# Block-sparse attention: window maxima of the later two heads behind the other heads' fine maxima, first selection ahead of all window maxima, and less work in the first block

### What is the reference?

```
q, k, v   = x @ w_qkv                        # 1024 tokens
ck, cv    = mlp(blocks of 16 keys / values)  # 63 compressed blocks and one memory slot
csim      = q . ck * scale, causal by block  -> c_out = softmax(csim) @ cv
imp       = softmax(mean over 4 query heads of csim)
sel       = the 8 best blocks of imp, plus the token's own block
fsim      = rope(q) . rope(k) in the chosen blocks  -> f_out = softmax(fsim) @ v
ssim      = rope(q) . rope(k) in a window of 64     -> s_out = softmax(ssim) @ v
out       = g0 * c_out + g1 * f_out + g2 * s_out,   g = sigmoid(x @ w_gate + b_gate)
x         = x + out @ w_out
```

### What was edited?

1. `round_work`: for r >= 1 the order of a round's items becomes win 0, win 1, comp, comp, imp, first half of the fine items (heads 0 and 1), win 2, win 3, second half of the fine items. `win` 2 is due no earlier than 11 units into the round (`WIN_AT`) in place of 6.
2. `make_plan`: for round 0 the whole selection stands ahead of all four `win`.
3. The gates' addition and reciprocal leave the first block; they become four `gate` items (two token tiles of 8 heads each, 128x192), the first at the head of the second block, the others in rounds 1, 3 and 5. GpSimd's output waits for them.
4. First block's end: SP no longer waits for `write_queries(2)` and `(3)`, and `load_keys(1)` leaves it. `split` is allocated last, so that the second block's buffers don't overlie it while it is still read.
5. SP in the second block: `max_rows(0)` comes ahead of window keys 1 and of the second half of round 1's queries; `load_seen(2)` and `load_compressed(2)` go behind `bias_rows(1)` and `comp_max_rows(1)`; `load_keys(1)` stands ahead of the round loop, and its wait is at r = 2.

```diff
@@ project_a: allocation
-        split = m.sb("p1_split", [P, 4, 6, GRP], BF16)
...
+        split = m.sb("p1_split", [P, 4, 6, GRP], BF16)
@@ project_a: SP
                 write_queries(2)
-                load_keys(sp, S, A, 1)
                 write_queries(3)
                 sp.wait_ge(s_vs, 32)
                 sp.wait_ge(A["s_cmp"], 16 * 6)
                 sp.wait_ge(A["s_vc"], 16 * 2)
-                for i in range(1, 4):
-                    sp.wait_ge(A["s_qd"][i], 32)
+                sp.wait_ge(A["s_qd"][1], 32)
@@ project_a: VectorE
-                g = GT[:].rearrange("p u t c -> p (u t c)")
-                ve.wait_ge(s_gate, 1)
-                nc.vector.tensor_scalar(g, g, 1.0, None, ALU.add).then_inc(s_gate, 1)
-                ve.wait_ge(s_gate, 2)
-                nc.vector.reciprocal(g, g).then_inc(s_gate, 1)
@@ round_work
-    seq = []
     wins = [(1.25, "win", v, i) for i in range(SLOTS)] if v < ROUNDS else []
-    if w < ROUNDS:
-        seq += wins[:2] + [(1.25, "comp", w, 0), (1.25, "comp", w, 1), (1.5, "imp", w, 0)] + wins[2:]
-    else:
-        seq += wins
-    if v < ROUNDS:
-        seq += [(0.15 + n * ng * P * (t + 1) / 960.0, "fine", v, i)
-                for i, (u, t, g, ng, n) in enumerate(fine_items(v // 2))]
-    return seq
+    comps = [(1.25, "comp", w, 0), (1.25, "comp", w, 1), (1.5, "imp", w, 0)] if w < ROUNDS else []
+    fine = [(0.15 + n * ng * P * (t + 1) / 960.0, "fine", v, i)
+            for i, (u, t, g, ng, n) in enumerate(fine_items(v // 2))] if v < ROUNDS else []
+    if r <= 0:
+        return wins[:2] + comps + wins[2:] + fine
+    half = len(fine) // 2
+    return wins[:2] + comps + fine[:half] + wins[2:] + fine[half:]
@@ make_plan
-    first = [(1.25, "comp", 0, 0), (1.25, "comp", 0, 1), (1.5, "imp", 0, 0), (1.25, "win", 0, 0)]
-    first = with_selection(first + [(1.25, "win", 0, i) for i in (1, 2, 3)], 0, 8)
+    first = [(1.25, "comp", 0, 0), (1.25, "comp", 0, 1), (1.5, "imp", 0, 0)]
+    first += [(SEL_COST.get(step, 0.18), "sel", 0, step) for step in SEL_STEPS[2:]] + [(0, "select", 0, 0)]
+    first += [(1.25, "win", 0, i) for i in range(SLOTS)]
...
-            at = max(lo + (hi - lo) * done / total, STEP_AT[SLOTS * r] + 6 if r and (tag, i) == ("win", 2) else at)
+            at = max(lo + (hi - lo) * done / total, STEP_AT[SLOTS * r] + WIN_AT if r and (tag, i) == ("win", 2) else at)
...
+    plan.append((-210, "gate", 0, 0))
+    plan += [(STEP_AT[SLOTS * (2 * T - 1)] + 12, "gate", T, 0) for T in range(1, QT // 2)]
@@ attention_a: SP, ahead of the round loop
                 load_queries(sp, S, A, 1, 0)
-                load_queries(sp, S, A, 1, 1)
+                max_rows(0)
                 window_key_rows(1)
                 load_window_keys(sp, A, 1)
-                load_seen(sp, I, A, 2)
-                load_compressed(sp, S, A, 2)
-                max_rows(0)
+                load_queries(sp, S, A, 1, 1)
                 bias_rows(1, 0)
                 bias_rows(1, 1)
                 comp_max_rows(1)
+                load_seen(sp, I, A, 2)
+                load_compressed(sp, S, A, 2)
                 window_key_rows(2)
-                sp.wait_ge(A["s_k"][1], 16 * 6)
+                sp.wait_ge(A["s_qd"][2], 32)
+                sp.wait_ge(A["s_qd"][3], 32)
+                load_keys(sp, S, A, 1)
@@ attention_a: SP, in the round loop
+                        if r == 2:
+                            sp.wait_ge(A["s_k"][1], 16 * 6)
                         load_window_keys(sp, A, r + 2)
@@ attention_a: VectorE and GpSimd
+                def gates(T):
+
+                    g = G["GT"][:, :, 2 * T:2 * T + 2, :].rearrange("p u t c -> p u (t c)")
+                    nc.vector.tensor_scalar(g, g, 1.0, None, ALU.add).then_inc(s_gate, 1)
+                    ve.wait_ge(s_gate, 2 * T + 1)
+                    nc.vector.reciprocal(g, g).then_inc(s_gate, 1)
...
+                    po.wait_ge(s_gate, 2 * T + 2)
```

More of the change, by code:

```diff
@@ L681 @@
 SEL_COST = {"esum": 0.65, "above": 0.15, "kept": 0.15, "sought": 0.15, "sel": 0.4}
-LAG, LAG_TRI, COLS_AT, OUT_AT, AHEAD = 3, 4, 0.3, 3.4, 9
+LAG, LAG_TRI, COLS_AT, OUT_AT, AHEAD, WIN_AT = 3, 4, 0.3, 3.4, 9, 11
 ROWS_USED = ("rcp",)
@@ L865, in attention_a @@
         s_rcp = sems("a_out_reciprocals")
+        s_gate = sems("a_gates_ready")
         sel = Steps(sems("a_selection_steps"), SEL_STEPS)
@@ L1379, in _ @@
                         reciprocals(x)
+                    elif tag == "gate":
+                        gates(x)
                     elif tag == "tsum":
```

### What did one profiled run look like?

How to read it: one execution, slowest core, us unless ns; L and a number is a source line. 1 busy time by engine, 2 the same in 40 slices (tenths; PEclk the granted TensorE clock), 3 DMA queues, 4 the chain that set the end, 5 groups by cost and what they waited for, 6 DMA issues and landing times. The chain is left out here.

```text
span 876.0 us, 19377 instructions; the slowest of 8 cores (859.5 to 876.0 us)
## 1 busy us (share of the span) xinstructions
PE 656.3 (75%) x6432; PEld 362.9 (41%) x6432; DVE 476.1 (54%) x927; ACT 376.8 (43%) x712; POOL 159.0 (18%) x413
## 2 busy tenths in 40 slices
PE   2952538666599798799699699898456479998768
PEld 2422325434355444356344344344243334453246
DVE  3673648368377387576488377010135487674042
ACT  1240104413446356364356377776214026566611
POOL 0062003214323232132122122242200000000000
PEclk9975568868789899799799799999678679999979
DMA  6686386141232501420202200000431210300000
GB/s 172 144 174 153 73 150 167 34 88 32 34 57 34 85 1 34 84 33 3 43 1 33 33 2 2 4 2 2 102 76 43 66 43 1 84 2 2 2 0 25
DMA packets 54258, 46.45 MB, mean 53 GB/s; under 512 B 11919, under 2 KB 49431, under 8 KB 53523
## 3 DMA queue, kind: packets, MB, share of 16 engines
q1 hardware_dynamic: 54099, 45.18, 24.6%
q0 software_dynamic: 64, 0.03, 0.1%
HBM read 32.86 MB, written 5.77 MB: 44 GB/s over the span
## 5 line engine op out<-in xcount | busy, mean ns | idle before, releaser
L1196 ACT ACTIVATE A_probs<-A_psum 128x512 f32<-128x512 f32 x384 | 214.7, 598 | 201.8 <-PE A_psum L986 198.5
L1283 DVE TENSOR_REDUCE A_max<-A_psum 128x1 f32<-128x768 f32 (+6 forms) x172 | 175.5, 1044 | 44.7 <-PE A_psum L986 43.1
L986 PE MATMUL A_psum<-A_K,A_Q 112*128 112x512 bf16 (+3 forms) x384 | 102.2, 361 | 26.4 <-DVE A_max L1283 14.6
L986 PE MATMUL A_psum<-A_Q,A_K 114*128 114x512 bf16 x288 | 103.6, 401 | 17.7 <-ACT A_probs L1196 12.4
L2477 DVE TENSOR_REDUCE B_max<-B_psum 128x1 f32<-128x512 f32 x128 | 80.9, 684 | 23.2 <-PE B_psum L2325 22.3
L2459 ACT ACTIVATE B_probs<-B_psum 128x512 f32<-128x512 f32 x128 | 72.0, 596 | 44.4 <-PE B_psum L2325 43.8
L986 PE MATMUL A_psum<-A_probs,Vf 128*32 128x256 f32 (+1 forms) x1280 | 83.9, 383 | 1.7 <-ACT A_probs L1196 1.2
L1270 DVE TENSOR_REDUCE A_max<-A_psum 128x8 f32<-128x1024 f32 x32 | 38.9, 1221 | 77.8 <-PE A_psum L986 76.9
L1425 POOL TENSOR_SCALAR_AFFINE_SELECT A_probs<-A_probs 128x256 f32<-128x256 f32 (+1 forms) x96 | 46.4, 485 | 128.0 <-ACT A_probs L1196 111.5
L986 PE MATMUL A_psum<-A_KW,A_Q 112*64 112x128 bf16 x512 | 28.0, 278 | 41.7 <-DMA A_Q<-qd 35.5
L986 PEld LDWEIGHTS A_psum<-A_K,A_Q 112*128 112x128 bf16 x384 | 29.9, 102 | 66.7 <-issue 57.5
(11 more groups left out here) (293 smaller groups left out, 1014.0 us busy)
## 6 DMA issues: line engine op xcount, KB each, us to landing
A_Qc<-in_qc_rows SPq DMA_DIRECT2D x8, 512.0 KB
A_Q<-A_biasT SPq DMA_DIRECT2D x32, 128.0 KB, 4.4
qd<-p_split SPq DMA_DIRECT2D x8, 384.0 KB, 4.7
A_Q<-qd SPq DMA_DIRECT2D x16, 192.0 KB
B_Dk<-in_b_dk SPq DMA_DIRECT2D x8, 384.0 KB
A_Q<-qd SPq DMA_DIRECT2D x16, 128.0 KB
A_Qc<-qd SPq DMA_DIRECT2D x8, 192.0 KB
A_KW<-A_K SPq DMA_DIRECT2D x12, 120.0 KB, 4.0
```

Of the source, the lines that this page charges most:

```text
L986: return nc.tensor.matmul(out, stationary, moving, start=start, stop=True, skip_group_check=True)
L1196: nc.scalar.activation(probs[:, e % NP, :], src, ACT.Exp, scale=SCALE_A).then_inc(s_ar, 1)
L1283: op = nc.vector.reduce_max(dst, src, AX)
```

### How long did it take before?

| | |
|---|---|
| time, median of 3 runs | 877.47 us (874.16 to 878.42) |
| the profiled execution's own time | 877.68 us |
| its span on the slowest core (core 3) | 876.0 us |
| spans of the 8 cores | 859.5 to 876.0 us |
| TensorE busy | 656.3 us, 75% |
| VectorE busy | 476.1 us, 54% |
| ACT busy | 376.8 us, 43% |
| second block: first score exponential to last | 130.7 to 615.5 us |

### Faster or slower?

Change in run time: -4.4%.

The changed kernel takes 836.8 us (median of 4 runs, 834.82 to 842.75) against 876.55 us (874.16 to 878.42) for the kernel before, a ratio of 0.9559 with a 95% interval of 0.9505 to 0.9614: 4.4% faster. The forecast was 835. In some executions of these kernels the cores of one die run at a lower clock and the time is some per cent longer; times and ratios here are of the executions without that. The profiled execution is the one of 834.82 us, span 833.1 us on core 3; the spans of the cores are 824.9 to 833.1 us.

A forecast was written before the change was run, and what follows sets the result against it. TensorE was taken to set the rounds' pace, held by query-transfer waits and the half clock behind them: 877.7 - 23.3 (waits) - 19.8 (half-clock work) + 0 + 0 + 0 = 834.6, forecast 835 us, range 817 to 856.

The forecast's parts named there:

- Term 1: Rounds 1 to 6: TensorE's six waits for query transfers ahead of `win` 2 go, 23.3 us gained.
- Term 2: Six stretches behind those waits: TensorE's 49.45 us of work at half clock shrinks by 0.4, 19.8 us gained.
- Term 3: Fine items held by VectorE's reductions: at most 10.5 us to gain by spreading, 18.4 us to lose, taken as zero.
- End of the first block: SP no longer awaits the last write, so the second block begins near 73.4, 7.2 us earlier.
- SP's new order: Second block's head: the 7.6 us gained ahead are spent before `comp` (2, 0), which runs at 131.9; zero gain.
- the bound of 9.9 us: Head of the second block: transfers for `comp` (2, 0) landing in 9.9 us, which would lose 5.5 us.
- the bound of 5.5: Head of the second block: at most 5.5 us to gain or lose from SP's reordered issues.
- Three gates beside TensorE's work: Rounds 1, 3 and 5: later gates, some 1.4 us each on VectorE, stand beside TensorE's work and cost nothing.
- A: Rounds: the waits go but TensorE's clock keeps falling to 1.2 GHz; 854.4 us, chance 0.16.
- B: More comes: the held 10.5 us as well, and 5.5 us at the block's head; 818.6 us, chance 0.16.
- C: Slower: 80 fine items brought forward hold TensorE 1.0 us each, deciding from 0.54 us; 915 us, chance 0.05.
- D: `win` 2 waits at its new place as long as before; 877 us, chance 0.05.

The follow-up runs named there:

- due-time kernel: The kernel before with only `win` 2 due no earlier than 11 units into a round in place of 6, item order kept: 871.91 us, ratio 0.9927.
- the profiled pair: The changed kernel with SP's previous order ahead of the round loop, without and with the gates back in the first block: 821.25 us and 813.38 us.
- the new order alone: The kernel before with only the new order of a round's items and 11 units for `win` 2: 825.56 us, ratio 0.9411.
- the last of the table: The changed kernel with only the gates' addition and reciprocal back at the end of the first block: 828.49 us, ratio 0.9415.

### Why was the prediction right, and which of its steps were not?

The time is right to 2 us, but by two misses that cancel, which is luck: rounds 1 to 6 gave 52.9 us where the sum had 43.1, and the head of the block lost 9.8 us where it had zero. Of the signs it named, rounds 2 to 6 were to be 6 to 9 us shorter each; they are 7.6, 6.4, 10.0, 10.4 and 10.9 us shorter. One reading ahead of it was loose too: not every round had a slice at 6 or 7 tenths, round 3's lowest reads 8.

- **Term 1, the six waits, 23.3 us.** They are gone as said: 12.7 us in 2, from 35.5 in 8. What their removal is worth depends on the crowd behind them. The due-time kernel took away 18.3 us and gained some 7, as the same crowd still stood there. With the items spread, 13 us of kept waits cost 18.5 us in rounds 2 to 6.
- **Term 2, work at half clock, 19.8 us.** The size holds: TensorE's busy time in the rounds fell by 23.2 us. The cause named was the wait; in the due-time kernel the clock fell in the crowd of all six rounds, in two of them with no wait for a transfer ahead. The wait is a cause as well, but alone it holds the clock down for less long. Here the sum by the Trainium skill ("TensorE: Matmul & The Clock Gate", Terms), 30.4 us for this term, is further from the 23.2 us measured than the one by rows.
- **Term 3, crowding, put at zero. This step failed.** It was a sum of 10.5 us to gain and 18.4 to lose. The loss did not come: VectorE's holds of this kind fell to 12.4 us in 26, though 80 items stand in new places, and those behind window maxima, which the sum did not count, fell from 12.6 us to 1.7. The gain came: idle time fell 29.7 us, 6.4 more than the waits' 23.3, with the new wait of round 1 already taken off. And crowding was a cause of term 2: without the crowd, and with 15 of the 23.3 us of waits kept, TensorE is busy 20.7 us less than before (299.3 against 320.0), and 43 of the 53 us are gained.
- **The later `win` 2 in round 1: not in the sum.** The forecast asked only what hides the transfer. In round 1 `win` 2 and 3 had themselves hidden the wait for the selection rows; behind it they leave TensorE 3.83 us idle and the clock at half, some 5 us (50.9 against 45.4).
- **End of the first block, -7.2 us.** Measured -6.2 (80.60 to 74.41), and the row turn that ended at 119.36 ends at 112.69, forecast 111.8. With SP's old order 6 us of it reach the end.
- **SP's new order, spent again: zero. Mis-sized.** The place was right, a wait ahead of `comp` (2, 0), but its transfers, issued from 124.05 to 128.75, land 7.2 us after the last, not 4.4, and `comp` (2, 0) runs at 135.99, not 131.9. That is inside the bound of 9.9 us. What was left out is what comes next: `values` of round 0 stand behind it, then a hole of 4.86 us in TensorE, and `win` (2, 0) waits its 6.6 us all the same, so that the head lost 9.8 us in place of 0, beyond the bound of 5.5. The hole is not all of it: cores 0, 1, 2 and 6 of the changed kernel have none, and their round 1 begins 7.2 to 9.8 us later as well.
- **Three gates beside TensorE's work: nothing. Wrong.** They cost 4.4 us by the two steps of the profiled pair, and moving all four back gave 8 us by medians (821.25 to 813.38). The cover named was VectorE's idle share of round 6, an average; two reductions that free TensorE's banks stand right beside the gate, and there VectorE has no idle time.
- **The rivals.** A (854.4, the clock does not return) is refuted: rounds 4 to 7 read 1.00. The rule behind it in the Trainium skill ("TensorE: Matmul & The Clock Gate", A second HAM failure mode), clock lost to brief stops between groups of matmuls over PSUM banks, is not borne out for stops like round 5's (3.79 us idle in 55.20, clock 1.00); in the crowds, with TensorE busy 0.98 of 4.00 us, a loss of this form is seen. B came half: idle time fell by 6.4 us more than the waits, of its 10.5, but the head's 5.5 us came with the other sign. C would need 0.54 us of new holding an item; all holds together are 14.1 us, half of those before. D would have left the 35.5 us of waits.

### What carries over to other kernels?

When a stretch reads half clock behind a wait, look at the work that follows too: small TensorE items that each wait for VectorE's reduction of the one before, with nothing between them, hold TensorE and the clock by themselves. Spread them between independent work first, then move the wait. An item that is moved may have been the cover of another wait: look at what it leaves behind, round by round, since one due time need not suit all. And a small VectorE item, here 2.2 us, is not free because the engine is idle 40% of a stretch: put it where no bank waits behind it, or keep it in an earlier block that ends later anyway. A load moved behind the urgent ones needs its own first use checked, since everything behind that use in the engine's order moves with it.

### What did the runs show of the hardware?

In the changed kernel TensorE stands still for 4.86 us between two groups of `values`, and the profile names no releaser for it ("issue"). The stretch around it, changed kernel:

```profile
146.00:150.00 4.00, 0.00 (x0) 0.00 (x0) 3.09 (x12) 0.00 (x0) 0.37 (x1) 0.76 1.03 242
```

TensorE and ACT do nothing for 4 us while the 16 DMA engines are full (share 1.03) and move 242 GB/s of weights. Such holes stood in other kernels as well: 6.81 us in that of the new order alone, at 140 to 147 us, and in the last of the table 4.51 us, ahead of this group:

```profile
256.04 0.31 PE L988 MATMUL A_psum<-A_probs,Va 128*32 128x64 f32 x5 [4.51 <-issue]
```

In that last one the DMA engines are busy only 0.28 of the time, so full DMA engines are not what all the holes have in common. What they do have in common is a transfer of DMA queue 8. The page of the changed kernel lists this queue as "instruction":

```profile
q8 instruction: 56, 0.92, 0.5%
```

Its transfers are of 16 KB and stand some 10 us apart in this block. Over all eight cores of all the kernels here, TensorE has 25 such holes of over 2.5 us between 120 and 620 us, and each ends 2.3 to 3.4 us after the start of one of these transfers: the three above 2.7, 2.8 and 2.5 us after it. So TensorE waiting for its own instructions would fit. No run here tests it, and what makes such a transfer late stays open.
